# An AdaLN block with two attentions and a two-layer local attention: start, projection steps, semaphores and tick tables of its attention half changed

**Profiler page.** One profiled execution on the slowest core, in us unless ns is written; L12 is line 12 of the kernel. 1 busy time (PEld: TensorE's weight loads), 2 busy tenths in 40 slices (PEclk: granted clock), 3 DMA queues, 4 the chain that ended last, 5 costly groups with the idle time before them and its releaser, 6 DMA issues.

```text
span 1369.1 us, 36780 instructions
## 1 busy us (share of the span) xinstructions
PE 1176.2 (86%) x15602; PEld 698.9 (51%) x15602; DVE 987.5 (72%) x1573; ACT 821.8 (60%) x1218; POOL 437.6 (32%) x577
## 2 busy tenths in 40 slices
PE   3268888789888887867899999999999999999986
PEld 2123334344434554535566666666666666666653
DVE  4836765759575866869578777877778777877755
ACT  2179878788786664533555556455655566555641
POOL 1203030201013443665453333333433333333410
PEclk8579999999999998988899999999999999999997
DMA  3011302021021333110021011011110110111101
GB/s 97 5 38 44 124 29 85 18 92 32 17 94 32 125 109 109 48 45 18 17 76 26 21 26 26 21 25 26 29 26 22 25 26 22 27 24 26 29 6 62
DMA packets 37330, 59.79 MB, mean 44 GB/s; under 512 B 6416, under 2 KB 12464, under 8 KB 37168
## 3 DMA queue, kind: packets, MB, share of 16 engines
q1 hardware_dynamic: 37168, 57.44, 14.4%
HBM read 22.58 MB, written 16.78 MB: 29 GB/s over the span
## 4 chain that ended last, share of the span: by engine, by line
PE 46%; DVE 5%; issue 2%; ACT 1%; POOL 1%; DVEq 0%; POOLq 0%; ACTq 0%
PE psum L1229 8%; PE psum L1365 7%; PE psum L1318 5%; PE psum L1249 4%; PE psum L1340 4%; PE psum L1304 4%; PE psum L1239 4%; PE psum L1391 3%; DVE ffn_neg_max L1714 2%; PE psum L1289 1%; PE psum L1326 1%; PE psum L1295 1%; ACT ffn_hn L1570 1%; PE psum L1357 1%; PE psum L1261 1%
## 5 line engine op out<-in xcount | busy, mean ns | idle before, releaser
L742 ACT ACTIVATE att_probs<-psum 128x1024 f32<-128x1024 f32 (+2 forms) x384 | 355.8, 993 | 128.9 <-PE psum L586 127.3
L1661 POOL TENSOR_TENSOR ffn_rot<-ffn_rot,ffn_rot_sin 128x512 f32<-128x512 f32 x128 | 160.3, 1274 | 385.6 <-DVE ffn_rot L1692 385.6
L630 PE MATMUL psum<-att_probs,att_v 128*32 128x256 f32 (+3 forms) x3712 | 205.4, 349 | 2.2 <-DVE att_probs L905 1.3
L586 PE MATMUL psum<-att_q_stack,att_k_parts 64*128 64x512 bf16 (+4 forms) x1280 | 143.5, 299 | 43.6 <-ACT att_probs L742 28.6
L905 DVE TENSOR_TENSOR att_probs<-att_probs,att_causal_mask 128x1024 f32<-128x1024 f32 (+1 forms) x80 | 85.0, 1066 | 87.9 <-ACT att_probs L742 87.9
L630 PEld LDWEIGHTS psum<-att_probs,att_v 128*32 128x32 f32 x3712 | 97.0, 112 | 69.3 <-issue 40.5
L586 PEld LDWEIGHTS psum<-att_q_stack,att_k_parts 64*128 64x128 bf16 x1280 | 44.3, 95 | 146.4 <-ACT att_probs L742 88.6
L1543 ACT ACTIVATE ffn_max_t<-psum 68x128 bf16<-68x128 bf16 x64 | 17.4, 273 | 152.2 <-PE psum L1277 152.0
L1550 ACT ACTIVATE ffn_probs<-psum 128x1024 f32<-128x1024 f32 x64 | 65.6, 1025 | 59.2 <-PE psum L1304 59.2
L1512 ACT ACTIVATE ffn_sq<-psum 128x512 f32<-128x512 f32 x128 | 75.3, 594 | 27.9 <-PE psum L1229 27.7
L489 POOL TENSOR_TENSOR att_probs<-att_probs,att_local_mask 128x480 f32<-128x480 f32 (+1 forms) x48 | 61.9, 1295 | 79.9 <-ACT att_probs L742 79.8
(11 more groups left out here) (217 smaller groups left out, 2497.0 us busy)
## 6 DMA issues: line engine op xcount, KB each, us to landing
ffn_v_back<-ffn_v SPq DMA_DIRECT2D x120, 130.0 KB, 2.4
att_q_stack<-q_rows SPq DMA_DIRECT2D x28, 512.0 KB, 3.6
q_rows<-att_q_high SPq DMA_DIRECT2D x21, 256.0 KB, 4.5
q_rows<-att_q_mid SPq DMA_DIRECT2D x21, 256.0 KB, 4.2
q_rows<-att_q_low SPq DMA_DIRECT2D x14, 256.0 KB, 4.2
xres<-in_hidden SPq DMA_DIRECT2D x4, 512.0 KB, 4.3
out<-ffn_qk_t SPq DMA_DIRECT2D x3, 512.0 KB, 3.2
att_q_stack<-att_q_high SPq DMA_DIRECT2D x24, 32.0 KB, 2.0
```

The source lines that it names most:

```text
L586: ins = T.matmul(psum[:, banks[i] + at:banks[i] + at + width], k_parts[rows, p % 3, j, kt * P:(kt + 1) * P], q_stack[rows, turn % 2, j, q0 ...
L630: ins = T.matmul(psum[32 * g:32 * g + V_PAD, (4 + cc) * BANK + lo - cc * BANK: (4 + cc) * BANK + hi - cc * BANK], v[:, p % 4, kt, g, shift ...
L742: act.activation(probs[:, n % E_BUFS, 2 * j:2 * j + 2, 0:width], ps2((step % 2) * 2).rearrange("p (h c) -> p h c", h=2)[:, :, 0:width], AC ...
L1661: steps.did(pool.tensor_tensor(out, out, halves(k.rot_sin[:, n % 2, :])[:, :, 1 - half, :], ALU.add), g["added"] if half else None)
```

**Old kernel.**

| what | before |
|---|---|
| time, median of 3 | 1372.8 us (1368.52 to 1373.02) |
| the profiled execution | 1370.85 us, span 1369.1 us |
| granted TensorE clock, mean | 0.944 of full speed |
| busy: TensorE, VectorE, ScalarE, GpSimd | 1176.2, 987.5, 821.8, 437.6 us |
| first score product | 75.44 us |

**Task.**

```python
mod = silu(c) @ wmod                     # 4 x 768: shift1, scale1, gate1, shift2, scale2, gate2
                                         # gate = sign(gate) * max(abs(gate), 0.25)
h = layernorm(x) * (1 + scale1) + shift1
h = h + global_attn(rmsnorm(h) * norm1_w)       # causal, 16 query heads and 4 key heads of 8, k and v through a latent of 32
h = h + local_attn(rmsnorm(h) * norm2_w)        # the same heads, window of 32
x = x + gate1 * h
# then: layernorm, scale2, shift2, two layers of (window-64 attention, 8 heads of 64, and a gated MLP), gate2, residual

def rmsnorm(x): return x * rsqrt(mean(x * x) + 1e-6)
def attn(x):    # q and k: projected, rotated (rope), then normed per head
    q, k, v = split(x @ wq), split(x @ wk), split(x @ wv)
    q, k = qk_norm(rope(q)), qk_norm(rope(k))       # x * rsqrt(mean(x * x) + 1e-6)
    return merge(softmax(mask(q @ k.T / sqrt(8))) @ v) @ wo
```

**Modification.**

- `prepare` loads the first block, then conditioning and modulation matrix, then the weights on SyncE's queue; masks, rotation tables and output weights go over ScalarE's queue. Modulation products and the whole norm of block 0 move into it, and the weight copies go from VectorE to GpSimd.
- The rows are transposed and projected unscaled. The queries and keys are left unscaled, with an epsilon of their own (`eps_row`) in the head norm, and VectorE scales the values by the row's root when it copies them from PSUM; before, ScalarE copied them.
- The value products of a unit were all issued after the second score step of a tick; now the first half follows the first score step and the second half the second.
- One table of steps for every phase takes the place of one relaxed table for the six in the middle; the ticks of norms and outputs are moved too.
- The first turn's 16 gathers are issued by SyncE and ScalarE, 8 each.
- Semaphores live to the end of the program and are not cleared.

```diff
     def sem(self, name):
-        s = self.stack.enter_context(self.nc.semaphore(f"{self.prefix}_{name}"))
-        self.sems.append(s)
-        return s
-
-    def clear_semaphores(self):
-        with self.nc.Block() as block:
-            @block.sync
-            def _(sp):
-                for s in self.sems:
-                    sp.sem_clear(s)
+        return self.kept.enter_context(self.nc.semaphore(f"{self.prefix}_{name}"))
...
+def inverse_root(act, c, out, in_, signal):
+    c.did(act.activation(out, in_, ACT.Ln))
+    c.settle()
+    c.did(act.activation(out, out, ACT.Exp, scale=-0.5), signal)
...
+        h0 = keep.xs[:, 0, 0:S].rearrange("p (t d) -> p t d", t=TILES)
+        first_loads = [(cond[:], dram["cond"]), (keep.wmod, dram["wmod"])]
         loads = [
-            (keep.ident[:], dram["identity"]), (keep.eps[:], dram["eps"]),
-            (keep.wmod, dram["wmod"]),
+            (kv_up[:], dram["kv_up"]), (kv_down_t[:], dram["kv_down_t"]),
+            (keep.ident[:], dram["identity"]),
             (att.w_stage[0].rearrange("p (d h) -> p d h", h=HEADS), dram["g_wq"]), (att.w_stage[1], dram["l_wqkv"]),
+            (keep.norm_w[:], dram["norm_w"]),
+        ]
+        loads_too = [
+            (keep.rope_a[:], dram["rope_a"]), (keep.eps[:], dram["eps"]),
+            (keep.causal_mask[:], dram["causal_mask"]),
+            *[(keep.local_mask[:, i * SPAN_A:(i + 1) * SPAN_A], dram["local_mask"][:, 0, :]) for i in range(3)],
             (keep.w_o[0], dram["g_wo"]), (keep.w_o[1], dram["l_wo"]),
-            (keep.norm_w[:], dram["norm_w"]),
-            (keep.rope_a[:], dram["rope_a"]),
-            *[(keep.local_mask[:, i * SPAN_A:(i + 1) * SPAN_A], dram["local_mask"][:, 0, :]) for i in range(3)],
-            (keep.causal_mask[:], dram["causal_mask"]),
-            (kv_up[:], dram["kv_up"]), (kv_down_t[:], dram["kv_down_t"]), (cond[:], dram["cond"]),
         ]
...
                 sp.dma_start(keep.xres[:, 0], dram["hidden"][0, 0]).then_inc(att.x_loaded[0], 16)
+                for dst, src in first_loads:
+                    sp.dma_start(dst, src).then_inc(cond_loaded, 16)
...
+                for b in range(B):
+                    pe.wait_ge(cond_rep_ready, b + 1)
+                    for i in range(2):
+                        ins = nc.tensor.matmul(psum[:, (2 * b + i) * BANK:(2 * b + i) * BANK + 3 * D], att.cond_rep[:, b],
+                                               keep.wmod[:, i * 3 * D:(i + 1) * 3 * D], start=True, stop=True)
+                    ins.then_inc(mod_in_psum, 1)
                 pe.wait_ge(loaded, 16 * len(loads))
-
+                pe.wait_ge(mod_copied, 1)
...
+                c = Chain(act, act_steps)
+                for dst, src in loads_too:
+                    act.dma_start(dst, src).then_inc(loaded_too, 16)
+                act.preload_act_table_set(ROOTS_AND_EXP)
+                act.wait_ge(cond_loaded, 16 * len(first_loads))
                 act.activation(sig[:], cond[:], ACT.Exp, scale=-1.0).then_inc(sig_ready, 1)
+                act.wait_ge(silu_ready, 1)
+                for b in range(B):
+                    act.activation(att.cond_rep[:, b], widen(keep.silu[:, b:b + 1], [P, P]), ACT.Copy).then_inc(cond_rep_ready, 1)
+                act.wait_ge(row_sq_ready, 1)
+                inverse_root(act, c, tail.row_root[:], tail.row_sq[:], row_root_ready)
+                for b in range(B):
+                    act.wait_ge(mod_in_psum, b + 1)
+                    for i in range(2):
+                        src = psum[:, (2 * b + i) * BANK:(2 * b + i) * BANK + 3 * D]
+                        c.did(act.activation(tail.mod[:, b, i * 3 * D:(i + 1) * 3 * D], src, ACT.Copy),
+                              mod_copied if i else None)
+                c.settle()
...
+                V = nc.vector
+                dve.wait_ge(sig_ready, 1)
+                c.did(V.tensor_scalar_add(sig[:], sig[:], 1.0))
+                c.settle()
+                c.did(V.reciprocal(sig[:], sig[:]))
+                c.settle()
+                c.did(V.tensor_tensor(keep.silu[:], cond[:], sig[:], ALU.mult), silu_ready)
+                dve.wait_ge(att.x_loaded[0], 16)
+                statistics_of_rows(V, c, tail, keep, 0, row_sq_ready)
                 dve.wait_ge(loaded, 16 * len(loads))
-                c.did(nc.vector.tensor_copy(keep.ident_bf[:], keep.ident[:]))
-                heads = [w[:, 0:QK_COLS].rearrange("p (d h) -> p d h", h=QK_HEADS) for w in keep.w_qkv]
-                staged = [att.w_stage[0].rearrange("p (d h) -> p d h", h=HEADS),
-                          att.w_stage[1][:, 0:QK_COLS].rearrange("p (d h) -> p d h", h=QK_HEADS)]
+                c.did(V.tensor_copy(keep.ident_bf[:], keep.ident[:]))
+                dve.wait_ge(row_root_ready, 1)
+                newton_step(dve, c, tail.rstd[:], tail.row_refine[:], tail.row_root[:], tail.row_sq[:], None)
+                c.settle()
+                normed_rows(V, c, tail, keep, h0, 0, None)
+                dve.wait_ge(mod_copied, 1)
+                scale0 = tail.mod[:].rearrange("p b (i j d) -> p b i j d", i=2, j=3)[:, 0, :, 1, :]
+                c.did(V.tensor_scalar(scale0, scale0, 1.0, None, ALU.add))
+                c.settle()
+                scaled_and_shifted(V, c, tail, h0, 0, 1, 0, None)
+                dve.wait_ge(folded_in_psum, 1)
...
+                pool.wait_ge(loaded, 16 * len(loads))
                 for a in range(2):
-                    c.did(nc.vector.tensor_copy(
+                    c.did(pool.tensor_copy(
                         heads[a][:, :, 0:HEADS].rearrange("p d (r g) -> p d r g", r=GROUP),
                         staged[a][:, :, 0:HEADS].rearrange("p d (g r) -> p d r g", r=GROUP)))
...
+                pool.wait_ge(loaded_too, 16 * len(loads_too))
+                c.did(pool.tensor_scalar(keep.local_bf[:], keep.local_mask[:], -1.0, -HIDDEN, ALU.add, ALU.mult))
...
-LN_AT = (-14, -8, 10, 36)
-QKV_AT = (-10, -1, 25, 50, 75, 100, 125, 153)
-OUT_AT = ((23, 44, 47, 50), (70, 75, 94, 97), (100, 118, 120, 122), (144, 147, 149, 151),
-          (165, 167, 169, 176), (178, 180, 182, 184), (186, 190, 192, 194))
-POST_AT = (177, 186)
-
-RELAXED = dict(square=0, reduce=3, roots=6, scale=7, transpose=10, evacuate=11, project0=13, copy0=14, project1=16, copy1=17,
-               head_square=17, cos=18, head_reduce=20, head_roots=22, sin=21, newton=22, add=22, rotate=26, k_split=27,
-               q_transpose=29, q_hi=30, q_lo=31, k_transpose=33, k_hi=34, k_lo=34)
-FIRST = dict(square=0, reduce=0, roots=1, scale=1, transpose=2, evacuate=2, project0=3, copy0=3, project1=3, copy1=3,
-             head_square=4, cos=4, head_reduce=4, sin=5, add=5, head_roots=5, newton=5, rotate=5, k_split=5,
-             q_transpose=6, q_hi=6, q_lo=6, k_transpose=6, k_hi=6, k_lo=6)
-LAST = dict(square=0, reduce=1, roots=2, scale=3, transpose=7, evacuate=8, project0=9, copy0=9, project1=11, copy1=11,
-            head_square=11, cos=12, head_reduce=12, sin=13, add=14, head_roots=14, newton=15, rotate=16, k_split=16,
-            q_transpose=18, q_hi=19, q_lo=20, k_transpose=21, k_hi=22, k_lo=22)
-QKV_STEPS = (FIRST,) + (RELAXED,) * (len(PHASES) - 2) + (LAST,)
+LN_AT = (None, -5, 15, 23)
+QKV_AT = (-12, -2, 27, 60, 86, 106, 136, 153)
+OUT_AT = ((22, 42, 63, 67), (72, 90, 95, 97), (100, 113, 117, 123), (130, 147, 149, 151),
+          (164, 166, 173, 175), (177, 179, 182, 185), (186, 188, 191, 195))
+POST_AT = (176, 184)
+
+FIRST = dict(square=0, transpose=0, reduce=0, evacuate=1, roots=1, refine=1, project0=2, project1=2, copy0=3, scale0=3,
+             copy1=3, scale1=3, head_square=3, cos=3, head_reduce=3, head_roots=4, sin=4, add=4, newton=4, rotate=4,
+             q_transpose=5, q_hi=5, k_split=5, q_lo=6, k_transpose=6, k_hi=6, k_lo=6)
+QKV_STEPS = (FIRST,
+             dict(square=0, transpose=9, evacuate=10, reduce=11, project0=12, roots=13, refine=13, copy0=13,
+                  scale0=15, project1=15, copy1=15, scale1=15, cos=15, head_square=17, head_reduce=18, sin=21,
+                  head_roots=23, newton=23, add=25, rotate=28, k_split=29, q_hi=30, q_transpose=31, q_lo=32, k_lo=33,
+                  k_transpose=35, k_hi=35),
...
+LN_STEPS = (None, dict(stats=0, roots=1, norm=1, shift=1),
+            dict(stats=0, roots=6, norm=6, shift=12),
+            dict(stats=0, roots=4, norm=8, shift=9))
+POST_STEPS = (dict(gate=0, stats=2, roots=6, norm=6, shift=7, transpose=11, evacuate=11),
+              dict(gate=0, stats=3, roots=5, norm=5, shift=10))
+MODULATE_AT = -10
+FIRST_GATHER_AT = -5
+FIRST_TICK, LAST_TICK = -12, 197
...
-                        for j in range(2):
+                        for j in range(1 if turn == 0 else 2):
...
-                        pool.wait_ge(xrt_in_psum, p)
+                        pool.wait_ge(row_sq_ready, row_turn["qkv", p - 1] + 1)
...
-            for b in range(B):
-                pe.wait_ge(cond_rep_ready, b + 1)
-                for i in range(2):
```

(136 more changed lines are left out.)

55 lines of the change are left out of this document (18 added, 37 removed).

**Forecast.** The prediction took the kernel as bound by a serial start, then by ScalarE's exponentials, which TensorE feeds with gaps. Start 27, end of attention half 4.5 and middle 13 us, together 44 off 1372.8, gave about 1328 us (1308 to 1348).

**After the run.** Change in run time: -3.8%.

The changed kernel takes 1319.03 us (median of 4 runs, 1318.51 to 1319.87), the kernel before 1371.69 us beside it: ratio 0.9624, interval 0.9606 to 0.9641, 52.7 us less. The profiled execution has a span of 1317.2 us.

The account below looks back on a forecast made before the run.

Parts of the forecast that it names:

- The start: Serial stretch before the first score: five savings summing to 27 us, bringing the first score from 75.44 to near 48 us.
- squares of the first block begin earlier: In the start: with loads reordered over two queues, the squares begin near 15 us instead of 24.06 us, 9 us earlier.
- transposes without scaling, squares to projection: In the start: statistics and scaling leave the path, projection about 4 us after the squares instead of 8.65; 4.5 us saved.
- VectorE free, projection to rotation: In the start: rotation no longer waits while VectorE does the next block's norm, which now comes later; 4 us saved.
- no GpSimd work beside, rotation to query transposes: In the start: GpSimd's work for the next block leaves this stretch, worth about 2 us.
- order and two queues, query transposes to first score: In the start: query transposes stop waiting for half the key split, first gathers use two queues; together about 8 us.
- Clearing the semaphores: At the end of the attention half: clearing holds TensorE for 5.6 us; dropping it was counted as 4.5 us saved.
- The middle: Stream of exponentials, where ScalarE waited 71.4 us for scores in 400 us: 13 us counted back.
- values split between the two score steps: In the middle: shortens TensorE's turn between scores; part of the 13 us, with no size of its own.
- less copying: In the middle: ScalarE loses eight phases of value copies; part of the 13 us, with no size of its own.
- The risk named: At phase changes: late projections stall seven changes by 7 us each, 49 us, giving 1378 us; chance of slower 0.02.

**Why the prediction was right in time and wrong in one of its terms.**

**What shortened the kernel.** Forecast were about 1328 us, with 1308 to 1348 us as the range; measured were 1319.0 us. The 52 us saved have two large causes. The first block reaches the first score 24.5 us sooner (50.94 instead of 75.44 us). The stream of exponentials is 21.6 us shorter (490.2 instead of 511.8 us), and that is the fit of the new tick tables to the rest of the changed kernel: with the old tables put back the changed kernel took 1355.5 us instead of 1319.0 us, and with the same instructions but the row statistics some ticks earlier and some transposes 3 to 4 ticks later 1345.0 us. Neither part does it by itself: the second to eighth phase took 430.6 us before, 433.7 us with all of the change but the tables, 433.5 us with the new tables in the kernel before, and 405.6 us with both. The end of the attention half gave 7.1 us.

**The start: near, 27 us forecast and 24.5 us measured.** Term by term (the five forecast terms add to 27.5 us, which the forecast rounded to 27):

| step | forecast | measured |
|---|---|---|
| squares of the first block begin earlier | 9 | 6.7 (24.06 to 17.35 us) |
| transposes without scaling, squares to projection | 4.5 | 4.6 (8.65 to 4.09) |
| VectorE free, projection to rotation | 4 | 4.1 (10.59 to 6.53) |
| no GpSimd work beside, rotation to query transposes | 2 | 3.2 (13.73 to 10.57) |
| order and two queues, query transposes to first score | 8 | 6.0 (18.41 to 12.40) |

The first was too large because the squares stand behind VectorE's whole norm of the block, which runs from 7.44 to 16.64 us, and start 0.7 us later, when the `prepare` block has ended; the last because ScalarE's gathers wait behind its copy of the keys, 2.8 us after SyncE's. That the start passes on to the end held nearly in full: with loads and first gathers on one queue the first score came 6.9 us later and the kernel took 6.4 us more.

**Clearing the semaphores: the cause right, 4.5 us forecast, 3.6 to 3.8 us measured.** The wait of 5.6 us that the forecast started from is counted from TensorE's last product and holds VectorE's last addition too. From the last addition to the second half's first product there were 4.36 us before and 0.54 us after; with the clearing put back alone there were 4.10 us. The time of that kernel, 1320.8 us, is too near 1319.0 us for the runs to tell it apart. The other 3.3 us of the end lie between the last exponential and that addition, and were not forecast.

**The middle: the direction right, 13 us against 21.6 us, and the reason given for it wrong.** That the total came within 9 us owes something to luck: by the reasons given the middle would have won next to nothing. The forecast named first that values split between the two score steps would shorten TensorE's turn, then less copying, and left the tables open. The split does nothing: undone in the changed kernel, 1317.9 us instead of 1319.0 us; made alone in the kernel before, ratio 0.9995 (0.9982 to 1.0008). It did move TensorE's wait for exponentials (28.2 us without it, 10.4 us with it), a wait of an engine that had time. Fewer value copies on ScalarE and no scaling pass on VectorE give nothing visible by themselves either: with old tables and all the rest of the change the second to eighth phase took 433.7 us, in the kernel before 430.6 us.

What was missed is how much lies in where each side step stands. Each engine takes its program in order, so a side step whose input is late stops the scores or exponentials behind it. In the kernel before, transposes that waited for a copy which VectorE reached late held TensorE 7.67 us, and ScalarE then waited 8.72 us for scores; waits of ScalarE for scores of over 2.5 us made up 37.9 us of the stream there and 15.0 us in the changed kernel. In the run with the statistics earlier, a root of 0.21 us held ScalarE 5.78 us, and TensorE then waited 6.28 us for the exponential. TensorE's granted clock over the stream rose with that, from 0.94 to 0.97; how much of the 21.6 us it carries stays open. The Trainium skill, page "Trainium Architecture — The Big Picture", section "What this means for kernel authors", says that engines run independently and that one blocks another only through a semaphore between them; these rows show that a single such wait is also paid by all the work that stands behind it on both engines.

**The risk named was a real one.** It said that tables and value multiplications which make phase changes stall could turn the gain round, at about 1378 us. The new tables put on the kernel before, whose rows must be scaled before they are transposed, made it 1383.7 us instead of 1370.9 us; two stalls of 6 us each lay inside its first phase, not at a phase change. The risk did not come to pass because the tables came with the kernel that they fit. By how much the unscaled rows alone are needed for them stays open. So do the 8.4 us that the first and the last two phases give back; in the first, which gives back 3.4 us, ScalarE stood 3.60 us before a copy of queries whose transposes came late, while the kernel before has no wait over 2.5 us in that phase.

**What to carry to other kernels.**

Where in-order engines walk a static schedule beside a nearly full one, time the side steps by when their inputs are really there, and look in the timeline for short instructions with a long idle time ahead of them; after any change of the work the schedule has to be fitted anew. A serial start is worth nearly its full length: see which transfer the first instruction waits for, and send that one first. A wait that falls on an engine with slack, as TensorE's for the exponentials here, is no forecast of time.

**What the runs showed of the hardware that was not expected.**

The same pair of VectorE multiplications took 3.25 us with GpSimd at work beside it and 1.55 us without, and a scaling of 160 columns just ahead of it 1.77 us, against 0.24 us later in the same kernel. Before, with GpSimd's multiplications and additions in the same stretch, the same scaling later with GpSimd idle, and the pair after (timelines):

```profile
46.73 2.00 POOL L1031 TENSOR_TENSOR xs<-xs,tail_space 128x1024 f32<-128x1024 f32 x1
47.05 1.77 DVE L950 TENSOR_SCALAR att_mean_sq<-att_mean_sq 128x160 f32<-128x160 f32 x1
48.75 3.25 DVE L955 TENSOR_TENSOR att_rot<-att_qk,att_rope_a 128x640 f32<-128x640 f32 x2
48.87 2.44 POOL L504 TENSOR_TENSOR tail_space<-xs 128x1024 f32<-128x1024 f32 x1
...
502.15 0.24 DVE L950 TENSOR_SCALAR att_mean_sq<-att_mean_sq 128x160 f32<-128x160 f32 x1
```

```profile
31.95 1.55 DVE L1000 TENSOR_TENSOR att_rot<-att_qk,att_rope_a 128x640 f32<-128x640 f32 x2
```

The same section of that page of the Trainium skill says that VectorE and GpSimd share a pair of ports to SBUF under an exclusive lock. The trace agrees: the scaling ended 0.1 us after GpSimd's addition, and the second multiplication of the pair 0.7 us, about its own length, after GpSimd's. The pair lost 1.7 us and the scaling 1.45 us against the 0.32 us of its successor in the changed kernel; together that is nearly all of the 3.2 us that this part of the start gained. A reduction of 128x1280 elements on VectorE took 2.31 us both beside GpSimd's first addition and, in the changed kernel, with GpSimd idle. The same shows in the stream: with the old tables in the changed kernel a split and a cast that take 0.62 and 0.74 us alone took 2.20 and 2.43 us beside GpSimd, which is 3.3 us of a stall of 6.44 us on TensorE.
